# Four edits of a five-pass graph network kernel: takes and squares on ScalarE, sums by basis instead of by relation, batched one-hots with constants in PSUM

**Profiler page.** The page is one execution under the profiler, slowest core; times in us unless marked ns, Lnnn a source line. Parts: engine busy times, 40 slices in busy tenths (PEclk is TensorE's granted clock), DMA queues, the critical chain, the costliest instruction groups (busy, mean ns, idle before and its releaser), DMA issues.

```text
span 3327.4 us, 70395 instructions
## 1 busy us (share of the span) xinstructions
PE 2458.7 (74%) x11593; PEld 1776.3 (53%) x11641; DVE 2074.9 (62%) x7393; ACT 1552.4 (47%) x4317; POOL 2293.0 (69%) x2379
## 2 busy tenths in 40 slices
PE   2899999999899987666666666665666666666666
PEld 2666666666667445555555555553444454444453
DVE  7787777777777235666666666663555555555556
ACT  3666666665666126666666666660222222222221
POOL 4777777777776007777777777775777777777771
PEclk9999999999999986667777777775776767676766
DMA  4556555555776852121212112121222212121121
GB/s 136 105 113 110 110 109 110 110 110 109 131 152 122 273 170 53 53 53 53 53 53 53 53 53 53 53 53 48 53 53 52 53 52 53 52 52 53 52 53 28
DMA packets 278998, 271.11 MB, mean 81 GB/s; under 512 B 203798, under 2 KB 220704, under 8 KB 278816
## 3 DMA queue, kind: packets, MB, share of 16 engines
q0 software_dynamic: 75264, 154.29, 21.4%
q1 hardware_dynamic: 203680, 116.24, 14.2%
HBM read 203.75 MB, written 66.61 MB: 81 GB/s over the span
## 4 chain that ended last, share of the span: by engine, by line
PE 32%; POOL 21%; issue 20%; DMA 11%; DVE 7%; ACT 4%; ACTq 3%; DVEq 1%; POOLq 0%; SPq 0%; PEldq 0%
POOL work L555 21%; PE bank L993 11%; DMA work<-node_table,stage 11%; PE bank L969 9%; PE bank L1034 4%; PE bank L1174 4%; DVE agg L1469 3%; ACT agg L683 2%; ACTq L672 1%; PE bank L1030 1%; PE bank L998 1%; PE bank L976 1%; ACT stage L708 1%; ACT agg L701 1%; PE bank L1098 1%
## 5 line engine op out<-in xcount | busy, mean ns | idle before, releaser
L555 POOL DMA_INDIRECT work<-node_table,stage x2352 | 2282.1, 970 | 962.0 <-issue 829.6
L969 PE MATMUL bank<-work 128*128 128x140 f32 (+1 forms) x4704 | 1145.0, 364 | 663.5 <-DMA work<-node_table,stage 355.5
L969 PEld LDWEIGHTS bank<-work 128*128 128x128 f32 x4704 | 831.9, 235 | 923.2 <-DMA work<-node_table,stage 339.7
L993 PE MATMUL bank<-agg 128*128 128x350 f32 (+1 forms) x2352 | 808.2, 456 | 0.0
L1416 DVE TENSOR_TENSOR agg<-agg,bank 128x140 f32 (+1 forms) x1176 | 339.4, 289 | 495.7 <-PE bank L969 450.9
L683 ACT ACTIVATE agg<-iota,agg 128x128 f32<-128x128 f32 x1580 | 540.3, 390 | 198.0 <-issue 182.5
L1384 DVE TENSOR_SCALAR work<-iota,key 128x140 f32<-128x140 f32 x1580 | 408.1, 300 | 307.6 <-issue 252.5
L701 ACT ACTIVATE agg<-bank 128x350 f32 x784 | 371.0, 473 | 477.6 <-PE bank L998 234.9
L993 PEld LDWEIGHTS bank<-agg 128*128 128x128 f32 (+1 forms) x2352 | 364.1, 168 | 115.8 <-issue 2.4
L693 ACT ACTIVATE agg<-agg,cols 128x256 f32<-128x256 f32 (+1 forms) x790 | 401.7, 508 | 29.5
L708 ACT ACTIVATE stage<-src 128x4 int32 (+1 forms) x588 | 115.5, 196 | 580.0 <-PE bank L969 580.0
(11 more groups left out here) (167 smaller groups left out, 1512.4 us busy)
## 6 DMA issues: line engine op xcount, KB each, us to landing
adjacency_weights<-agg SPq DMA_DIRECT2D x245, 240.0 KB
agg<-adjacency_weights SPq DMA_DIRECT2D x30, 1280.0 KB, 6.9
work<-node_table,stage POOLq DMA_INDIRECT x2352
agg<-in_logits SPq DMA_DIRECT2D x1, 3920.0 KB, 15.1
node_table<-work SPq DMA_DIRECT2D x48, 64.0 KB
out<-x SPq DMA_DIRECT2D x6, 256.0 KB
node_table<-hb SPq DMA_DIRECT2D x4, 320.0 KB
agg<-adjacency_weights SPq DMA_DIRECT2D x5, 132.5 KB, 3.2
```

Of the source, the lines that this page charges most:

```text
L555: return pool.indirect_dma_start(dst, None, table, bass.IndirectOffsetOnAxis(ap=index, axis=0))
L969: last = pe.matmul(ps[:, 0:n], msg[:, s, :], oh[:, s % (OHRING * GT), 0:n], start=(j == 0), stop=(j == GT - 1))
L993: last = pe.matmul(pa, lo, a, start=(j == 0), stop=(j == GT - 1 and carry is None))
```

**Old kernel.**

- median of three runs: 3328.68 us (3327.5 to 3329.15)
- the profiled execution: 3329.2 us, span 3327.4 us
- PE / DVE / ACT / POOL busy in it: 2458.7 / 2074.9 / 1552.4 / 2293.0 us
- granted TensorE clock, mean: 0.801
- chain that ended last: PE 32%, POOL 21%, issue 20%, DMA 11%, DVE 7%, ACT 4%
- GpSimd's gathers (L555): 2352, of 970 ns in the mean

**Computes.**

```python
h = relu(layernorm(x))
# L0: 8 relations, weights mixed from 4 bases
W = einsum('rb,bio->rio', w_comp, bases)
agg = segment_sum(h[src] * edge_weight[:, None], edge_type * N + dst, 8 * N)
x = x + einsum('rni,rio->no', agg.reshape(8, N, -1), W)
# L1: weighted mean over the in-edges, one matrix, skip
h = relu(layernorm(x))
x = x + h + alpha * ((segment_sum(h[src] * w[:, None], dst, N) / deg) @ W1.T + b1)
# L2: twice a relational mean, with relu between
type10 = argmax(edge_attr[:, 16:-16], axis=1)
rgcn = lambda h: einsum('nrd,rdo->no', mean_by(dst, type10)(h[src]), w_rel) + h @ root + b
x = x + rgcn_b(relu(rgcn_a(relu(layernorm(x)))))
# L3: mean, root, rows brought to length one
h = relu(layernorm(x))
o = mean_by(dst)(h[src]) @ W_rel.T + b_rel + h @ W_root.T
x = x + o / maximum(norm(o, axis=-1, keepdims=True), 1e-12)
```

**Change tried.**

- The takes of passes 0 and 2 are done by ScalarE instead of VectorE (pass 3's already were).
- Pass 0 sums by basis: each edge's row goes, with its weight and the four coefficients of its relation, into 4 x 14 columns instead of 8 x 14, and the block is then multiplied by the 4 bases instead of by 8 mixed matrices; the mixing of weights (`dve_mix`) is gone from the fast path.
- For that, VectorE makes pass 0's one-hots for eight tiles at once: seven operations per four groups, which read their constants and the coefficients from PSUM (bank 4, free in pass 0), in place of one `tensor_scalar` for each tile and two batched ones.
- At the end, the sum of squares of each block is one ScalarE activation instead of a VectorE `tensor_tensor_reduce`.

The relations found in pass 0's loop, and the norms finished chunk by chunk at the end, were there before and stay.

```diff
...
 PE_LOADS = {0: 4}
 PASSES = 5
 FIN = 24
-TAKEN_BY_ACT = [3]
+TAKEN_BY_ACT = [0, 2, 3]
 EXTRA = 8
 FIRST_TILES, BODY_TILES = 104, 40
 FLUSHES = 5
 RELS = [R0, 1, R2, R2, 1]
+SUMS = {0: NBASES, 2: R2, 3: R2}
 WEIGHTED = [True, True, False, False, False]
 GATHER = {0: 0, 2: 1, 3: 2}
 DENSE = {1: 0}
...
         work = sb("work", [P, NB * F + RING * GT * F + OHRING * GT * R2 * WIN])
         h2 = work[:, 0:NB * F].rearrange("p (b f) -> p b f", f=F)
         msg = work[:, NB * F:NB * F + RING * GT * F].rearrange("p (s f) -> p s f", f=F)
-        oh = work[:, NB * F + RING * GT * F:].rearrange("p (s c) -> p s c", c=R2 * WIN)
+        oh_w = work[:, NB * F + RING * GT * F:]
+        oh = oh_w.rearrange("p (s c) -> p s c", c=R2 * WIN)
+        oh_b = oh_w[:, 0:2 * HALF * GT * NBASES * WIN].rearrange("p (h s c) -> p h s c", h=2, c=NBASES * WIN)
         g_msg = work[:, 0:F]
         wide = work[:, F:F + NC * CHUNK].rearrange("p (c n) -> p c n", n=CHUNK)
         t_oh = sb("t_oh", [P, 2, HALF * GT, R2], BF16)
         n_oh = sb("n_oh", [P, 2, HALF * GT, WIN], BF16)
+        t8_oh = sb("t8_oh", [P, HALF * GT, R0], BF16)
         wts = sb("wts", [P, R2, F])
         root = sb("root", [P, F])
         bias = sb("bias", [P, F])
...
         aT = carve(CHUNK)
         col_pieces = col[0]
         pieces = carve(PIECES * PIECE * CHUNK).rearrange("p (s b n) -> p s b n", s=PIECES, n=CHUNK)
+
+        picked = carve(HALF * GT * NBASES * R0).rearrange("p (s c r) -> p s c r", c=NBASES, r=R0)
         col[0] = col_pass
...
         POOL_PREP = 9 + 2 * -(-NB // SLOTS)
+
+        iota_p = bank[4][:, 0:EMB]
+        comp_p = bank[4][:, EMB:EMB + R0 * NBASES].rearrange("p (c r) -> p c r", c=NBASES)
+        coef_p = bank[4][:, EMB + R0 * NBASES:EMB + (R0 + HALF * GT) * NBASES].rearrange("p (s c) -> p s c", c=NBASES)
+
+
+        OH0 = -(-(NG + LAG) // HALF) * HALF
+        oh_before = {0: 0, 2: OH0, 3: OH0 + NG + LAG}
+
         def take(engine, k, b):
-            n, q = RELS[k] + (k in COUNTS), GATHER[k] * NB
+            n, q = SUMS[k] + (k in COUNTS), GATHER[k] * NB
             slot = ring[:, 0:n, bass.ds(ring_place(b), P)]
             groups = BODY * b + (BODY + BEHIND)
             groups = min(groups, NG) if isinstance(b, int) else groups
...
             act_deviation(act, k, NFULL)
             act_nodes(act, k, NFULL)
             act_root4(act, NFULL)
+            act.wait_ge(zeroed, len(GATHER) * NB)
             for c in range(NC):
                 b0, b1 = c * SLOTS, min((c + 1) * SLOTS, NB)
-                act.wait_ge(y_ready, b1)
+                for b in range(b0, b1):
+                    m = rows(b)
+                    act.wait_ge(y_ready, b + 1)
+                    act.activation(ring_w[0:m, b * F:(b + 1) * F], h2[0:m, b, :], ACT.Square,
+                                   accum_out=rstd[0:m, b:b + 1]).then_inc(squared, 1)
+                act.wait_ge(squared, b1)
                 act.activation(rstd[:, b0:b1], rstd[:, b0:b1], ACT.Sqrt).then_inc(norm_ready, 1)
         def act_dense_pass(act, k):
...
         def pe_group(pe, k, g, u, ring_no, parity, carry):
-            gi, n = GATHER[k], RELS[k] * WIN
+            gi, n = GATHER[k], SUMS[k] * WIN
             ps = bank[u % BANKS]
-            pe.wait_ge(oh_ready, g + (gi * (NG + LAG) + 1))
+            pe.wait_ge(oh_ready, g + (oh_before[k] + 1))
             pe.wait_ge(acc_done, g + (gi * NG + 1))
             for j in range(GT):
                 s = u * GT + j
                 pe.wait_ge(gathered[s], ring_no * 16 + 16 * (gi * ITER + 1))
-                last = pe.matmul(ps[:, 0:n], msg[:, s, :], oh[:, s % (OHRING * GT), 0:n],
-                                 start=(j == 0), stop=(j == GT - 1))
+                hot = (oh_b[:, u // HALF, s % (HALF * GT), :] if k == 0 else
+                       oh[:, s % (OHRING * GT), 0:n])
+                last = pe.matmul(ps[:, 0:n], msg[:, s, :], hot, start=(j == 0), stop=(j == GT - 1))
             if k in COUNTS:
                 for j in range(GT):
...
             if k in ROOTS:
                 pe.wait_ge(hT_ready, b + (ROOTS[k] * NB + 2))
             if k == 0:
-                for r in range(R0):
-                    pe.matmul(bank[5][0:m, 0:F], S[:, r, 0:m], wts[:, r, :], start=(r == 0), stop=(r == R0 - 1))
-                last = pe.transpose(bank[7][0:m, 0:R2], S[0:R2, R0, 0:m], ident[0:R2, 0:R2])
+                for r in range(NBASES):
+                    pe.matmul(bank[5][0:m, 0:F], S[:, r, 0:m], basis[:, r, :], start=(r == 0),
+                              stop=(r == NBASES - 1))
+                last = pe.transpose(bank[7][0:m, 0:R2], S[0:R2, NBASES, 0:m], ident[0:R2, 0:R2])
             elif k in GATHER:
                 for r in range(R2):
                     last = pe.matmul(bank[5 + r // 4][0:m, (r % 4) * F:(r % 4 + 1) * F],
...
         def dve_build(dve, k, g, slot):
-            gi, n = GATHER[k], RELS[k] * WIN
+            gi, n = GATHER[k], SUMS[k] * WIN
             if k in COUNTS and slot % HALF == 0:
                 h = (slot // HALF) % 2
                 tiles = HALF * GT
+                def coef_on(ins, i):
+                    ins.then_inc(coef_step, 1)
+                    dve.wait_ge(coef_step, g + i)
+
+                dve.tensor_tensor(t8_oh[:, :, :], iota_p[:, 0:R0].unsqueeze(1).broadcast_to([P, tiles, R0]),
+                                  key[:, bass.ds(GT * g, tiles)].unsqueeze(2).broadcast_to([P, tiles, R0]),
+                                  ALU.is_equal).then_inc(coef_step, 1)
                 dve.wait_ge(seg_done, g + (gi * NG + HALF))
-                dve.tensor_tensor(n_oh[:, h, :, :], iota[:, 0:WIN].unsqueeze(1).broadcast_to([P, tiles, WIN]),
+                dve.tensor_tensor(n_oh[:, h, :, :], iota_p[:, 0:WIN].unsqueeze(1).broadcast_to([P, tiles, WIN]),
                                   local[:, bass.ds(GT * g, tiles)].unsqueeze(2).broadcast_to([P, tiles, WIN]),
                                   ALU.is_equal)
-                dve.tensor_tensor(t_oh[:, h, :, :], iota[:, 0:R2].unsqueeze(1).broadcast_to([P, tiles, R2]),
+                dve.tensor_tensor(t_oh[:, h, :, :], iota_p[:, 0:R2].unsqueeze(1).broadcast_to([P, tiles, R2]),
                                   type10[:, bass.ds(GT * g, tiles)].unsqueeze(2).broadcast_to([P, tiles, R2]),
                                   ALU.is_equal)
-            dve.wait_ge(seg_done, g + (gi * NG + RING - OHRING + 1))
-            for j in range(GT):
-                c = bass.ds(GT * g + j, 1)
-                o = oh[:, (slot * GT + j) % (OHRING * GT), 0:n]
-                if WEIGHTED[k]:
-                    last = dve.tensor_scalar(o, iota[:, 0:n], key[:, c], weight[:, c], ALU.is_equal, ALU.mult)
-                else:
-                    last = dve.tensor_scalar(o, iota[:, 0:n], key[:, c], None, ALU.is_equal)
-            last.then_inc(oh_ready, 1)
+
+                dve.wait_ge(coef_step, g + 1)
+                coef_on(dve.tensor_tensor(picked[:, :, :, :],
+                                          t8_oh[:, :, :].unsqueeze(2).broadcast_to([P, tiles, NBASES, R0]),
+                                          comp_p.unsqueeze(1).broadcast_to([P, tiles, NBASES, R0]), ALU.mult), 2)
+                coef_on(dve.tensor_reduce(coef_p, picked[:, :, :, :], X, ALU.add), 3)
+                coef_on(dve.tensor_tensor(coef_p, coef_p,
+                                          weight[:, bass.ds(GT * g, tiles)].unsqueeze(2).broadcast_to(
+                                              [P, tiles, NBASES]), ALU.mult), 4)
+                dve.tensor_tensor(oh_b[:, h, :, :].rearrange("p s (c n) -> p s c n", n=WIN),
+                                  n_oh[:, h, :, :].unsqueeze(2).broadcast_to([P, tiles, NBASES, WIN]),
+                                  coef_p.unsqueeze(3).broadcast_to([P, tiles, NBASES, WIN]),
+                                  ALU.mult).then_inc(oh_ready, HALF)
+
+            if k != 0:
+                dve.wait_ge(seg_done, g + (gi * NG + RING - OHRING + 1))
+                for j in range(GT):
+                    last = dve.tensor_scalar(oh[:, (slot * GT + j) % (OHRING * GT), 0:n], iota[:, 0:n],
+                                             key[:, bass.ds(GT * g + j, 1)], None, ALU.is_equal)
+                last.then_inc(oh_ready, 1)
             if k not in BUILDS:
                 return
...
             dve.wait_ge(acc_done, g + (gi * NG + BANKS))
             ps = bank[u % BANKS]
-            slices = RELS[k] + (k in COUNTS)
+            slices = SUMS[k] + (k in COUNTS)
             win = ring[:, 0:slices, bass.ds(place, WIN)]
             dve.tensor_tensor(win, win, ps[:, 0:slices * WIN].rearrange("p (r n) -> p r n", n=WIN),
                               ALU.add).then_inc(acc_done, 1)
...
         def dve_fold(dve, k, b):
-            q, n = b + k * NB, RELS[k] + (k in COUNTS)
+            q, n = b + k * NB, SUMS[k] + (k in COUNTS)
             tail = ring[:, 0:n, SLOTS * P:SLOTS * P + WIN]
```

(19 more changed lines are left out.)

**Effect.** New time over old: 0.9877, so faster.

The changed kernel takes 3286.3 us (median of four runs, 3282.8 to 3294.5) against 3328.8 us before: a ratio of 0.9877, with a 95% interval of 0.9858 to 0.9895. That is 42.5 us less. No trace places the other 7.7 us.

The account below looks back on a forecast made before the run. The prediction took GpSimd's gathers to bound passes 0, 2 and 3. Its terms, 31 + 6 + 5 + 3 - 1 = 44 us off 3328.7, gave about 3285 us; with less staging wait it expected 3281, within 3250 to 3312.

Parts of the forecast that it names:

- takes: Passes 0 and 2: moving 25 takes in each to ScalarE saves 0.63 us of gather time apiece, about 31 us.
- constants: Pass 0: reading constants from PSUM may give back about 6 us of the gathers' stretching outside the takes.
- mixing: Early in pass 0: mixing weights, some 9 us of VectorE, holds the ring back; dropping it gives about 5 us.
- the end: Last blocks: VectorE loses 0.29 us and a wait per block, 25 times; ScalarE and TensorE then set the pace; 3 us.
- added setup: Setup work that the change adds: costs 1 us.
- less waiting of GpSimd for ScalarE's staging: GpSimd's waits for staged indices: could add some microseconds of gain, taking 3285 to a likeliest 3281 us.
- GpSimd's gathers set the pace: Passes 0, 2 and 3: 784 gathers each without a gap, 0.94 us or more apiece after 0.30 us of issue.
- halving the columns of TensorE's sums: Pass 0: mostly off the path, with half the block products; gives TensorE room and no more.
- The lower clock in pass 0: Pass 0: TensorE, less busy, is granted the lower clock as in passes 2 and 3, 0.99 against 0.70.
- the strongest way to a slower kernel: Pass 0: delayed adds, delayed staging or lower clock cost 50 us, ending about 3335 us; slower by over 0.2%: 0.07.

**Why the prediction was right, and which terms were mis-sized.**

The forecast was 3281 us with a range of 3250 to 3312; the kernel took 3286.3 us, and the sum of its terms had given 3285. The mechanism held. That the sum came within 1.3 us is luck in part: in the profiled executions pass 2 gave 16.2 us where 15.8 were counted, but pass 0 only 12.1 where its terms (takes, constants, mixing) made 27, the end 5.6 where 3 were counted, and the stretch between passes 0 and 2 another 2.3, for which there was no term. Another 7.7 us lie between the profiled execution and the median, and no trace places them. The 1 us for added setup cannot be seen: the first gather starts at 43.03 us after and 42.97 before. The 4 us that took the forecast from 3285 to 3281, less waiting of GpSimd for ScalarE's staging, did not come: in pass 0 that waiting rose from 9.3 to 14.0 us.

**What bounds the kernel.** It was said that GpSimd's gathers set the pace of passes 0, 2 and 3, and that halving the columns of TensorE's sums would bring little. That held. In pass 0 TensorE was busy for 861 us of 950, and what shrank was the gathers' own time, 987 to 967 ns (from 110 us on). That GpSimd issues them without a gap is true of passes 2 and 3; in pass 0 of the kernel before it waited 9.3 us beyond its issue. In pass 2, where TensorE's work did not change at all, 16.2 us were gained.

**The main cause: the copies of the takes stretched the gathers.** Two kernels show it. With the takes of passes 0 and 2 moved to ScalarE and nothing else, the kernel took 3306.3 us against 3327.9, 21.5 us of the 42.5. With the takes left on VectorE but written as an add of a zero in PSUM and a copy from PSUM, so that in pass 2 they lasted 2.96 us instead of 1.64, it took 3309.3 us. VectorE's load was not what they cost, then; a gather of 0.94 us that lay beside both copies took up to 1.81 us. The other edits together are worth the remaining 21.0 us by the medians. The traces show 8.8 us of it, as the profiled execution with the takes alone moved is the shortest of its four and the changed kernel's is the longest; how these 21.0 us divide is in part argued.

**A term mis-sized: the takes of pass 0.** The prediction counted 0.63 us for each of 25 takes in both passes, 31 us. In pass 2 the moved takes gave 18.0 us against 15.8 counted, and in pass 0 only 8.1 us. The term was read from a take of pass 2, where both copies are fast (0.81 and 0.83 us). In pass 0 the copy out of the ring, 1152 columns, takes 1.34 us, more for fewer columns, and the gather beside it stays at 0.94 us; only the zeroing copy, 0.83 us, stretches one, as these lines of the kernel before show:

```profile
735.56 0.94 POOL L555 DMA_INDIRECT work<-node_table,stage  x1 [0.30 <-issue]
735.63 1.34 DVE L632 COPY agg<-agg 128x1152 f32 x1
736.81 1.12 POOL L555 DMA_INDIRECT work<-node_table,stage  x1 [0.30 <-issue]
737.12 0.83 DVE L635 COPY agg<-cols 128x1152 f32 x1 [0.15 <-DVE agg L632]
738.24 1.02 POOL L555 DMA_INDIRECT work<-node_table,stage  x1 [0.30 <-issue]
```

The gather of 1.02 us begins after both copies and is not theirs. Over pass 0 from 110 us on, the gathers beside a copy are together 7.4 us longer than 0.944 us each, against 13.6 us in pass 2.

**The constants in PSUM.** About 6 us were given to them. With those constants and coefficients in SBUF instead, the changed kernel took 3301.3 us, 15.0 us more, and its gathers in pass 0 took 995 ns instead of 969. The batched one-hots would thus have made the gathers of pass 0 as slow as before or slower (the kernel before has 991 ns over the whole pass); the constants in PSUM turn that into 969. Against the kernel with only the takes moved (978 ns over the whole pass), the sums by basis with their new one-hots bring 9 ns for each of 784 gathers, about 7 us: close to the 6 that were forecast, as the net of two larger effects. Only 4.0 us of it reached the span of pass 0's gathers (1016.3 to 1012.3 us), as GpSimd waited more.

**The mixing.** About 5 us were forecast. The wait of 5.28 us that GpSimd had at 99 us before is gone (with only the takes moved it was still there, 5.21 us), and so the term held; but waits elsewhere took its place.

**The lower clock in pass 0.** The prediction named it as a part of the strongest way to a slower kernel, and left it out of the sum. It came in part. With fewer columns TensorE reaches the newest gather sooner and then stands still, as here in the changed kernel, where it waits 1.46 and 2.00 us for a gather's rows to land (us; busy and instructions of PE, PEld, DVE, ACT and POOL; granted clock; DMA share; GB/s):

```profile
290.00:297.50 7.50, 6.98 (x40) 5.21 (x38) 5.23 (x18) 5.44 (x17) 5.83 (x6) 1.00 1.18 96
297.50:302.50 5.00, 1.54 (x8) 1.23 (x8) 1.15 (x3) 1.78 (x5) 3.78 (x4) 0.85 0.69 92
302.50:320.00 17.50, 17.50 (x52) 12.26 (x52) 7.83 (x23) 6.44 (x18) 11.34 (x12) 0.50 0.42 101
320.00:330.00 10.00, 9.66 (x51) 7.16 (x50) 7.08 (x22) 7.75 (x21) 5.84 (x6) 0.92 0.30 64
```

TensorE is busy for 1.54 us of 5, and then has the clock at 0.50, its lower level of 1.2 GHz, for the next 17.5 us; in these it is full, and GpSimd waits for it. Between 110 and 1055 us the granted clock, in stretches of 5 us, amounts to 61 us at the lower level after, 10 us before, and none with the takes alone moved. GpSimd's waits in pass 0 beyond the issue were 14.0 us after against 9.3 before, although the stop of the mixing had gone. All but 3.2 us of them, a wait near 68 us that both kernels have, fall within a stretch at the lower level or less than 15 us behind one, so by estimate near 10 us of what the shorter gathers gave was taken back here in the profiled run. That the clock sets the price is argued: with the constants in SBUF, pass 0 had 72 us at the lower level and waits of only 8.7 us. The four runs spread over 11.6 us, where the kernel before spreads over 1.7, and why is not shown: the longest of the four has a mean granted clock of 0.791 and the shortest one of 0.789.

**The end.** 3 us were forecast, and 5.6 us came. Before, a chunk of the last stretch took 4.47 us from one square root to the next, set by VectorE's chain of product, wait and sum of squares (VectorE is busy for 20.00 of the 22 us from 3294 us on). After, the chunks come every 3.39 us, TensorE's own pace at a granted clock of 0.54 (it is busy for 21.01 of the 22 us from 3262 us on), and ScalarE's four squares fit within them. The kernel before, then the changed one:

```profile
3306.77 0.20 ACT L861 ACTIVATE rstd<-rstd 128x4 f32<-128x4 f32 x1 [4.25 <-DVE rstd L1554]
3311.24 0.20 ACT L861 ACTIVATE rstd<-rstd 128x4 f32<-128x4 f32 x1 [4.26 <-DVE rstd L1554]
...
3276.58 2.07 PE L1175 MATMUL bank<-agg,hb 128*128 128x128 f32 x8
...
3279.97 2.07 PE L1175 MATMUL bank<-agg,hb 128*128 128x128 f32 x8
```

**What stays open.** What the sums by basis bring without the moved takes is not known. The changed kernel with its takes and squares put back on VectorE took 3373.5 us, 45.6 more than the kernel before, from a cause of its own: gaps of about 4 us, twice in each turn of pass 0's first loop on VectorE, each with a packet of instructions arriving in it, and 228 packets in that queue instead of 38. Such gaps starve TensorE (the granted clock was 0.91 from 110 to 900 us, against 1.00 there before) and stop the staging for GpSimd. The changed kernel escapes them. Whether that is a matter of where the loop lies in memory was not tried. Some stretching is left, too: in the changed kernel's pass 0 from 110 us on, gathers are together 17.0 us longer than 0.944 us each, and 14.9 us of that is in gathers 0.1 us after whose start VectorE builds the dense adjacency matrix (one `tensor_scalar` of 350 columns).

**What to carry to other kernels.**

Where GpSimd issues indirect DMAs without a gap, look at the duration of each issue beside each kind of VectorE instruction before counting VectorE's busy time: a pair of copies of 0.8 us each cost up to 0.9 us of a gather, while an equivalent with an operand in PSUM, nearly twice as long, cost nothing that the trace shows. Read such a price at the place where it is to be saved, since the same pair at another shape cost about half. And when an edit makes TensorE faster in a stage that something else paces, look for the stretches where it runs dry, for the clock may fall after them.

**What the runs showed of the hardware that was not expected.**

- A copy of 1280 columns took 0.81 us in pass 2 and one of 1152 columns 1.34 us in pass 0. A gather wholly beside the slower one stayed at 0.94 us; one beside the faster one and the zeroing copy behind it took 1.81 us. Why 1152 columns are slower was not isolated by a run.
- VectorE operations with two operands in SBUF, no copies among them, stretched the gathers of a pass from 969 to 995 ns in the mean when their second operand moved from PSUM to SBUF. The Trainium skill, page "SBUF — State Buffer", section "Who interferes with whom", says that a VectorE instruction with two SBUF inputs contends with a GpSimd instruction that reads SBUF, and infers that the writing of a DMA's descriptors is not held up by it. The gather here reads its indices from `stage` in SBUF, so the first of the two fits the 26 ns per gather, or 15.0 us of the kernel; the run does not tell the reading of the indices from the writing of the descriptors.
- Taking five instructions out of a loop, or putting them back, can move a kernel by far more than they last: with the takes back in VectorE's loop the instruction queue's packets went from 39 to 228 and the kernel from 3286.3 to 3373.5 us (that run also puts back the squares at the end). The Trainium skill, page "Runtime: NRT & Kernel Launch", section "Instruction fetch mechanics", says that a taken branch to a target outside the two pages held makes the engine fetch before it goes on; by that rule the gaps at the loop's first operation, 58.0 us over 16 turns, are what one would see, and the trace agrees in that a packet of instructions starts in every one of them; no run here shows the place of the loop.
